# Local attention: logits of two row groups interleaved, and a tile's work spread over three steps

**Profile.** How to read it: one execution, slowest core, us unless ns; L and a number is a source line. 1 busy time by engine, 2 the same in 40 slices (tenths; PEclk the granted TensorE clock), 3 DMA queues, 4 the chain that set the end, 5 groups by cost and what they waited for, 6 DMA issues and landing times. The chain is left out here.

```text
span 1896.2 us, 49161 instructions
## 1 busy us (share of the span) xinstructions
PE 1780.6 (94%) x15940; PEld 1328.1 (70%) x15941; DVE 1433.9 (76%) x3546; ACT 1171.5 (62%) x3365; POOL 272.1 (14%) x506
## 2 busy tenths in 40 slices
PE   4989999999779999999999999999999999979997
PEld 2436777777556777777777777777777777767776
DVE  5984777777768888888888888888888888744445
ACT  1114888888527676777676767777677767633441
POOL 2212222121200100101001000010010000001552
PEclk9995999999859999999999999999999999989999
DMA  2007000000220100101001001010010100031224
GB/s 63 1 0 107 2 0 0 0 0 0 61 73 24 46 23 22 45 22 42 25 22 44 22 25 42 22 43 24 22 44 22 39 28 19 20 95 35 76 66 149
DMA packets 78964, 67.10 MB, mean 35 GB/s; under 512 B 15289, under 2 KB 67138, under 8 KB 78914
## 3 DMA queue, kind: packets, MB, share of 16 engines
q1 hardware_dynamic: 74562, 57.42, 10.3%
q0 software_dynamic: 4352, 9.05, 1.4%
HBM read 22.25 MB, written 18.25 MB: 21 GB/s over the span
## 5 line engine op out<-in xcount | busy, mean ns | idle before, releaser
L1331 DVE TENSOR_REDUCE smin<-psum 128x1 f32<-128x768 f32 (+7 forms) x512 | 369.0, 752 | 109.5 <-PE psum L1155 106.5
L1447 ACT ACTIVATE prob_long<-psum,smin 128x1024 f32<-128x1024 f32 (+3 forms) x256 | 243.8, 953 | 140.2 <-DVE smin L1331 140.1
L1171 PE MATMUL psum<-ident,prob_long 128*128 128x128 f32 x1664 | 235.9, 277 | 9.7 <-ACT probT_short L1456 9.3
L659 ACT ACTIVATE prob<-psum,smin 128x128 f32<-128x128 f32 x512 | 183.2, 385 | 89.2 <-DVE smin L608 89.2
L1171 PEld LDWEIGHTS psum<-ident,prob_long 128*128 128x128 f32 x1664 | 184.2, 141 | 37.8 <-issue 32.2
L1189 PE MATMUL psum<-probT_long,v 128*64 128x256 f32 (+1 forms) x1792 | 207.8, 371 | 0.0
L1456 ACT ACTIVATE probT_long<-psum 128x512 f32<-128x512 f32 x256 | 152.4, 595 | 87.7 <-PE psum L1171 85.5
L1340 DVE TENSOR_SCALAR prob_long<-prob_long,recip 128x1024 f32<-128x1024 f32 (+3 forms) x256 | 171.0, 668 | 9.1
L1189 PEld LDWEIGHTS psum<-probT_long,v 128*64 128x64 f32 x1792 | 122.9, 136 | 61.2 <-issue 16.4
L1152 PE MATMUL psum<-kh,qh 64*128 64x512 f32 (+3 forms) x768 | 157.2, 405 | 3.4 <-ACT prob_long L1447 2.1
L1347 DVE COPY probT_long<-psum 128x512 f32<-128x512 f32 (+3 forms) x256 | 124.8, 488 | 36.2 <-PE psum L1171 34.7
(11 more groups left out here) (247 smaller groups left out, 3656.8 us busy)
## 6 DMA issues: line engine op xcount, KB each, us to landing
xsb<-xT SPq DMA_DIRECT2D x33, 512.0 KB, 3.1
ws<-wqk SPq DMA_DIRECT2D x33, 256.0 KB, 2.3
rows_of_slots<-zero SPq DMA_DIRECT2D x9, 528.0 KB, 7.7
xg<-rows_of_slots SPq DMA_DIRECT2D x18, 264.0 KB, 2.6
rows<-rows_of_tokens SPq DMA_DIRECT2D x64, 64.0 KB, 1.8
yg<-results_of_tokens SPq DMA_DIRECT2D x16, 256.0 KB, 4.2
rows_of_tokens<-xn SPq DMA_DIRECT2D x8, 256.0 KB, 2.3
out_x<-x SPq DMA_DIRECT2D x8, 256.0 KB, 2.9
```

The source lines that it names most:

```text
L659: last = nc.scalar.activation(prob[:, h, :], bS[g % 2][:, (h % Q4) * P:(h % Q4 + 1) * P], ACT.Exp, bias=smin[:, h:h + 1], scale=-1.0, accu ...
L1171: last = nc.tensor.transpose(bank[:, (k - first) * P:(k - first + 1) * P], prob[j % 2][:, h, k * P:(k + 1) * P], core.ident[:])
L1331: nc.vector.tensor_reduce(smin[:, j, h:h + 1], logit_bank(j, h)[:, 0:n], AX.X, ALU.min).then_inc(smin_ready, 1)
L1447: nc.scalar.activation(prob[j % 2][:, h, 0:n], logit_bank(j, h)[:, 0:n], ACT.Exp, bias=smin[:, j, h:h + 1], scale=-1.0, accum_out=sums[:, ...
```

**Old kernel.**

- median of three runs: 1899.7 us
- the profiled execution: 1897.97 us, span 1896.2 us
- exponentials of the stage, first to last start: 153.0 to 498.2 us
- TensorE busy over the span: 1780.6 us (94%)
- VectorE: 1433.9 us (76%)
- ScalarE: 1171.5 us (62%)
- GpSimd: 272.1 us (14%)
- mean granted TensorE clock: 0.969

**Computes.**

```python
def _L0_attn_ref(x, w_qkv, w_out, b_out):
    ...
    logits = jnp.einsum('bnqhd,bnkhd->bhnqk', qb, kn) * scale
    ...
    rel = k_idx - W - q_idx
    win = (rel >= -pad) & (rel <= pad - 1)
    ...
    attn_local = jax.nn.softmax(jnp.where(valid[None, None], logits, NEG), axis=-1)
    out_local = jnp.einsum('bhnqk,bnkhd->bnqhd', attn_local, vn).reshape(B, N, H, Dh)
    kg = k[:, ::W]
    vg = v[:, ::W]
    attn_g = jax.nn.softmax(jnp.einsum('bnhd,bghd->bhng', q, kg) * scale, axis=-1)
    out_global = jnp.einsum('bhng,bghd->bnhd', attn_g, vg)
    return (out_local + out_global).reshape(B, N, C) @ w_out + b_out

xn = _layernorm(x, axis=-1)
x = x + _L0_attn_ref(xn, ...) + _L0_ffn_ref(xn, ...)
xn = _layernorm(x, axis=-1)
x = x + _L1_attn_ref(xn, ...) + _L1_ffn_ref(xn, ...)
```

**Change tried.** Four banks hold logits, one for each group. The logits of two groups (two sets of 32 rows) are made in one call, for each head two matmuls of one group and then two of the other. A tile's work is spread over three steps of the loop, and each engine has a new order; the output projection shares a bank with the values' output, the global logits share one with the value projection. GpSimd makes keys and queries first and signals them apart from the rest. The chained waits of VectorE become semaphores of their own.

```diff
...
-        bS, bP, bO, bV, bG, bY = core.bank[0:2], core.bank[2:4], core.bank[4], core.bank[5], core.bank[6], core.bank[7]
-        FRONT = 4
+        bS, bP, bO, bV = core.bank[0:4], core.bank[4:6], core.bank[6], core.bank[7]
+        bY, bG = bO, bV
+        FRONT = 2
...
                after(pool, s_done, NG * (it - 1))
+                cols = bass.ds(it * P, P)
+                wcols = bass.ds(it * P, KW)
+                nc.gpsimd.tensor_copy(kw[:, u, :], m.kT[:, wcols]).then_inc(front, 1)
+                nc.gpsimd.tensor_tensor(qe[:, u, :, :], bc(m.qT[:, cols], 1, Q0), bc(m.qmask4[:], 2, P), ALU.mult).then_inc(front, 1)
                 after(pool, v_done, it - 1)
                 after(pool, sg_done, it - 1)
-                cols = bass.ds(it * P, P)
-                wcols = bass.ds(it * P, KW)
-                nc.gpsimd.tensor_copy(xw[:, u, :], m.xnT[:, wcols]).then_inc(front, 1)
-                nc.gpsimd.tensor_copy(qt[:, u, :], m.qT[:, cols]).then_inc(front, 1)
-                nc.gpsimd.tensor_copy(kw[:, u, :], m.kT[:, wcols]).then_inc(front, 1)
-                nc.gpsimd.tensor_tensor(qe[:, u, :, :], bc(m.qT[:, cols], 1, Q0), bc(m.qmask4[:], 2, P), ALU.mult).then_inc(front, 1)
+                nc.gpsimd.tensor_copy(xw[:, u, :], m.xnT[:, wcols]).then_inc(front_x, 1)
+                nc.gpsimd.tensor_copy(qt[:, u, :], m.qT[:, cols]).then_inc(front_x, 1)
...
-            def slot(it, u, g):
-                if g == 3 and live(it - 2):
-                    dve.wait_ge(x_done, it - 1)
+            def stats(it):
+
+                dve.wait_ge(x_done, it + 1)
+                emit_tile_stats(nc, core.x, m.st, it)
+
+            def step(it, u):
+
                 if live(it):
-                    smallest(it, u, g)
-                old = entered(it, u, g, 1)
-                if live(old[0]):
-                    normalise(*old)
-                if g == 1 and live(it):
+                    smallest(it, u, 0)
+                if live(it - 1):
+                    normalise(it - 1, 1 - u, 2)
+                if live(it):
+                    smallest(it, u, 1)
+                if live(it - 1):
+                    normalise(it - 1, 1 - u, 3)
+                if live(it):
                     global_shift(it)
-                if g == 2 and live(it - 2):
+                    normalise(it, u, 0)
+                    smallest(it, u, 2)
+                    smallest(it, u, 3)
+                    normalise(it, u, 1)
+                if live(it - 2):
                     add(it - 2)
-                if g == 3 and live(it - 2):
-                    emit_tile_stats(nc, core.x, m.st, it - 2)
-                if g == 3 and live(it):
+                if live(it):
                     global_normalise(it)
-            run(dve, slot, chain.start)
+                if live(it - 2):
+                    stats(it - 2)
+            run(dve, step)
 
...
-            def slot(it, u, g):
-                if g == 0 and live(it - 2):
+            def step(it, u):
+
+                if live(it - 1):
+                    exps(it - 1, 1 - u, 2)
+                if live(it - 2):
+                    evict(it - 2, u, 3)
+                if live(it - 1):
+                    exps(it - 1, 1 - u, 3)
+                    keep_global(it - 1, 1 - u)
+                if live(it):
+                    exps(it, u, 0)
+                if live(it - 1):
+                    evict(it - 1, 1 - u, 0)
+                if live(it - 2):
                     keep_output(it - 2)
-                if g == 3 and live(it):
+                if live(it - 1):
+                    evict(it - 1, 1 - u, 1)
+                if live(it):
+                    exps(it, u, 1)
+                if live(it - 1):
+                    evict(it - 1, 1 - u, 2)
+                if live(it):
+                    global_exp(it)
                     keep_values(it, u)
-                if live(it):
-                    exps(it, u, g)
-                old = entered(it, u, g, TURN)
-                if live(old[0]):
-                    evict(*old)
-                if g == 0 and live(it - 1):
-                    keep_global(it - 1, 1 - u)
-                if g == 2 and live(it):
-                    global_exp(it)
-            run(act, slot, peel=4)
+            run(act, step)
 
...
-                after(pe, gpT_ready, it)
+                pe.wait_ge(gs_ready, it + 1)
                 for w in range(2):
                     last = nc.tensor.matmul(bV[:, w * C:(w + 1) * C], xw[:, u, w * W:w * W + P], m.wv[:], start=True, stop=True)
                 last.then_inc(v_done, 1)
 
             def global_logits(it, u):
-                after(pe, gs_ready, it)
+                pe.wait_ge(front_x, 2 * (it + 1))
+                after(pe, gpT_ready, it)
                 nc.tensor.matmul(bG[:, 0:H0 * G0], qt[:, u, :], kg[:, bass.ds(it // TB, 1)].rearrange("p b h g -> p (b h g)"),
                                  start=True, stop=True).then_inc(sg_done, 1)
 
...
                     last = nc.tensor.transpose(bV[:, f * P:(f + 1) * P], gpn[:, f * P:(f + 1) * P], core.ident[:])
                 last.then_inc(gpT_done, 1)
 
-            def logits(it, u, g):
-                if g == 0:
+            def logits(it, u, a):
+
+                if a == 0:
                     pe.wait_ge(front, FRONT * (it + 1))
-                after(pe, exp_done, NG * it + g - 1)
+                after(pe, exp_done, NG * (it - 1) + 2 * a + 2)
                 rows = m.mask[:, bass.ds((it // 2) % (TB // 2) + u, 1), :].broadcast_to([P, Q4, P])
-                nc.tensor.matmul(bS[g % 2][:].rearrange("p (h k) -> p h k", h=Q4), core.identb[:], rows, start=True, stop=False,
-                                 skip_group_check=True)
+                for g in (2 * a, 2 * a + 1):
+                    nc.tensor.matmul(bS[g][:].rearrange("p (h k) -> p h k", h=Q4), core.identb[:], rows, start=True, stop=False,
+                                     skip_group_check=True)
                 for h in range(Q4):
-                    for w in range(2):
-                        last = nc.tensor.matmul(bS[g % 2][w * W:(w + 1) * W, h * P:(h + 1) * P], qe[32 * g:32 * g + 32, u, h, w * W:(w + 1) * W],
-                                                kw[32 * g:32 * g + 32, u, w * W:w * W + P], start=False, stop=True, skip_group_check=True)
-                last.then_inc(s_done, 1)
+                    for g in (2 * a, 2 * a + 1):
+                        part = slice(32 * g, 32 * g + 32)
+                        for w in range(2):
+                            last = nc.tensor.matmul(bS[g][w * W:(w + 1) * W, h * P:(h + 1) * P], qe[part, u, h, w * W:(w + 1) * W],
+                                                    kw[part, u, w * W:w * W + P], start=False, stop=True, skip_group_check=True)
+                        if h == Q4 - 1:
+                            last.then_inc(s_done, 1)
 
             def turn(it, u, g):
                 pe.wait_ge(p_ready, NG * it + g + 1)
...
 
                 pe.wait_ge(vp_ready, it + 1)
                 pe.wait_ge(pT_out, NG * (it + 1))
-                after(pe, oT_ready, it)
+                after(pe, x_done, it)
                 for w in range(2):
                     for g in range(NG):
                         for j in range(Q4):
...
 
                 pe.wait_ge(gpT_ready, it + 1)
                 pe.wait_ge(oT_ready, it + 1)
-                after(pe, x_done, it)
                 for f in range(2):
                     nc.tensor.matmul(bY[:, 0:C], gpT[:, u, f, :], vgw[:, bass.ds(it // TB, 1), f, :].rearrange("p b c -> p (b c)"),
                                      start=(f == 0), stop=False)
                 nc.tensor.matmul(bY[:, 0:C], oT[:], m.w_outp[:], start=False, stop=True).then_inc(y_done, 1)
 
-            def slot(it, u, g):
+            def step(it, u):
+
                 if live(it):
-                    logits(it, u, g)
-                old = entered(it, u, g, TURN)
-                if live(old[0]):
-                    turn(*old)
-                if g == 0 and live(it - 1):
+                    logits(it, u, 0)
+                if live(it - 1):
                     global_turn(it - 1)
-                if g == 1 and live(it):
+                    turn(it - 1, 1 - u, 0)
+                if live(it - 2):
+                    values(it - 2, u)
+                if live(it - 1):
+                    turn(it - 1, 1 - u, 1)
+                if live(it):
                     global_logits(it, u)
-                if g == 1 and live(it - 2):
+                    logits(it, u, 1)
+                if live(it - 1):
+                    turn(it - 1, 1 - u, 2)
+                if live(it - 2):
                     project(it - 2, u)
-                if g == 2 and live(it):
+                if live(it):
                     local_values(it, u)
-                if g == 3 and live(it - 1):
-                    values(it - 1, 1 - u)
-            run(pe, slot, peel=4)
+                if live(it - 1):
```

(30 more changed lines are left out.)

**Forecast.** TensorE was taken to bound each local attention tile, then ScalarE at 9.3 us: 1.3 us saved on 32 tiles, 42 us, with 3 us from the slow-clock stretch offset by longer fill and drain; 1858 us, range 1842 to 1888.

**Effect.** The edit saved 3.6% of the run time.

| | before | after |
|---|---|---|
| median | 1899.76 us, 4 runs (1897.59 to 1900.13) | 1829.29 us, 4 runs (1829.0 to 1832.36) |
| ratio to before | | 0.9635, interval 0.962 to 0.965 |
| span of the profiled execution | 1896.2 us | 1827.1 us |
| start of a tile to the next, seventh to last tile | 10.45 us | 8.57 us |

The change makes the kernel 70 us faster (3.65% by the ratio, which is taken over the means of the runs).

A forecast was written before the change was run, and what follows sets the result against it.

The forecast's parts named there:

- a tile limited by ScalarE: Local attention stage: ScalarE's untouched 8.98 us plus 0.3 us of remaining waits, 9.3 us a tile, saving 1.3 us a tile.
- the stretch at slow clock: Start of the local attention stage, where TensorE binds harder: the change saves some 3 us more there.
- Four matmuls at once: Logit matmuls on TensorE: four in the array take 34 ns each, so a tile's 64 fall from 4.1 to 2.2 us.
- the interleaving alone: Logits on TensorE: interleaving two groups of 32 rows lets four small matmuls, not two, be in the array at once.
- 0.3 us for new waits: ScalarE in the local attention stage: some waits stay under the new order, say 0.3 us a tile.
- TensorE would need 8.5 us a tile: Local attention stage: with the logit matmuls shortened, TensorE needs some 8.5 us a tile and the path passes to ScalarE.
- way to the other side: Local stage: row groups do not overlap, TensorE keeps 10.2 us, new waits add 0.3 us a tile; 1909 us; slower had chance 0.10.

**Why the prediction was too cautious.**

The forecast was 1858 us, the measurement 1829.3 us. The direction and the mechanism at large held: TensorE was the limit of the stage, the logits were half of its work, the change shortens them, and the limit passes to ScalarE. Two terms of the sum failed: a tile limited by ScalarE was put at 9.3 us and took 8.57, and the stretch at slow clock was to give 3 us and gave 14.7.

**The main cause.** With the new order kept and a mask matmul set between the two groups, so that they cannot overlap, a tile took 10.15 us and the kernel 1890.0 us (ratio 0.9957). With both masks first and the two groups back to back, one after the other, it was 8.90 us and 1841.7 us. Interleaved, as in the change, 8.57 us and 1829.3 us. So nearly all of the 70 us comes from TensorE's shorter time for the same logit matmuls, 2.67 us for two groups with their masks against 2.05 and 1.56. Each against the kernel before, measured next to it, the new order with its banks gains 0.4% (ratio 0.9957), the groups back to back 2.4% more (0.9721), interleaving the last 0.9% (0.9635); by the tiles that is 0.30, 1.25 and 0.33 of the 1.88 us. Of the 61 us between the run with the mask and the change, the steady tiles make 47.5 and a shorter stretch at slow clock 7.6. Interleaving cut more of TensorE's work than those 0.33 us: from 8.90 to 7.99 us a tile, but from 8.57 us on ScalarE is the limit.

**Four matmuls at once take 34 ns each, 2.2 us a tile** (the prediction, from the matmuls by the values). Right in size: 64 matmul records a tile take 2 x 1.03 = 2.06 us, 32 ns each. They start in rounds of 109 ns with four in each, where before there were two. The page "TensorE: Matmul & The Clock Gate" of the Trainium skill says in Part 3 that matmuls placed on different groups of rows and of columns run at the same time in one array, and that a weight load overlaps a running matmul only where the group of rows differs. The records agree with the first, rounds of 109 ns holding four; no run here isolates weight loads.

**The credit was given to the interleaving alone.** That was not right. Issued in turn but without a full matmul in between, the second group starts 321 ns before the first group's last matmul starts, so half of the rounds are shared without any interleaving. A second part is the fixed cost at each end of a run of small matmuls: the first starts 309 ns after its mask, though two masks start 215 ns apart, and the turn starts about 200 ns after the last of them, where a round takes 109. Two calls for four halve this. By these gaps that is (309 - 215) + (200 - 109) = 0.19 us a call saved, some 0.4 us a tile: an estimate from the records. With the four shared rounds of 109 ns it gives 0.63 us a call, and 2.67 - 2.05 = 0.62 us were measured. The page "TensorEngine Tiling (Array Packing)" of the Trainium skill says under "Key Properties" that changing the tiling mode drains the engine; these gaps would agree, but no run here tells a drain from another start cost.

**ScalarE would need 8.98 us and wait 0.3, so 9.3 us a tile.** This is the step that failed most. It measured 8.57 us, with no wait for the minima in mid-stage. 8.98 was the busy share times a tile of 10.63 us. That tile was one of two kinds: they take 10.27 and 10.63 us by turns, 10.45 on average, so 0.15 us of the 8.98 was a misread period. And a busy share counts each last instruction of a burst to its end, while the next can start earlier: exponentials in a burst are listed with 0.36 to 0.42 us before and with 0.64 to 0.95 us after the change, and start 0.34 us apart in both. The mean busy time of 0.845 x 10.45 = 8.83 us became 8.57 us once ScalarE worked without a break; that the ends of bursts make all of the difference is read from the records, not tested. The 0.3 us for new waits were not needed. That ScalarE does set the time now was shown by leaving out its row sums: the tile fell to 7.99 us, with TensorE at 99.99%. The page "TensorEngine Tiling (Array Packing)" of the Trainium skill says under "PSUM Bottleneck" that packing does not speed up the emptying of PSUM, and that after a fourfold speedup of TensorE the copy out of it may become the limit. The trace agrees in kind, with a smaller speedup (2.67 to 1.56 us): ScalarE, which reads logits and turned results from PSUM, was busy for 100.00 of 100 us. In size, 9.3 - 8.57 = 0.73 us times 32 tiles is 23 us of the miss; the misread period took back 0.18 x 32 = 6 us, as it had made the saving look larger. The rest of the 29 us is the next term.

**The slow-clock stretch at the stage's start adds 3 us.** It gave 14.7 us. TensorE was at half clock (1.2 of 2.4 GHz) for some 37 us at the stage's start before the change, while it was 100% busy, and for about 10 us after. Three tiles in that stretch took 15.6 to 16.5 us each before the change; the 3 us left no room for the stretch itself becoming shorter. Over four tile intervals behind the second start the loss against the steady tile was 16.2 us before, 8.9 us with the mask between the groups, 0 with the groups back to back and 1.3 us in the change. It does not follow TensorE's load alone: with the groups back to back TensorE had more work than in the change, and yet its clock was at 2.4 GHz from 154 us on, before the first exponentials. What starts and ends the stretch was not tested and stays open.

**TensorE would need 8.5 us a tile.** It needs 7.99. The 8.5 came from the misread tile too: 98.4% of 10.45 us is 10.3, less 1.9 for the logits 8.4, and the fixed costs of two calls saved, some 0.4 us, give 8.0. It cost the forecast nothing, since ScalarE ends later. (The prediction has two values for TensorE's need before the change, 10.4 here and 10.2 in its way to the other side.)

**The way to the other side** (groups of rows do not overlap, and the new waits lengthen the tile by 0.3 us, 1909 us) has a counterpart: with no overlap the new order took 10.15 us a tile, 0.30 us less than before, not more. The waits it adds (values behind the addition to x, value projection behind the global shift) are covered by other work.

**The order matters as a condition.** The same interleaved logits in the old order, with the same shared banks, made the kernel slower: 1951.7 us and 12.7 us a tile. Of the 57 us the banks and their waits alone make 26 (the old order with them, but with one group's logits at a time, took 1922.4 us). The rest comes with making two groups' logits at once in the slot in which VectorE and ScalarE need them: ScalarE waited up to 3.6 us, and TensorE, with gaps, was granted 0.84 of its clock on average. The new order spreads a tile over three steps, so that no engine waits for what has just been begun; together with GpSimd's new order, and after what its banks cost, this is worth 6.6 us while TensorE has all its work. Once that work has shrunk it is worth about 120 us (1951.7 against 1829.3 us), the lower clock of the slower kernel included.

**What to carry to other kernels.**

Small matmuls on different groups of rows should stand next to each other, without a full-array matmul in between: two thirds of the gain came from that, before any interleaving (1.25 of 1.88 us a tile). When one engine's work is cut, take the next limit from the pace of its instruction starts in a dense burst, since a busy share at 85% overstated it here by 0.26 us a tile. Reordering the engines alone gained 0.4%, packing the array alone, with the banks that it needs, lost 2.8%; both together gained 3.65%.

**What the runs showed of the hardware.**

- Two sets of logits issued one after the other on different 32 rows overlap by themselves: the second set's first matmul started 500 ns after the first set's first, which ran on to starts at 821 ns.
- The same matmuls with one full-array matmul moved in between the two sets take 0.62 us longer (2.67 against 2.05 us, masks included).
- TensorE that fell to 82% busy by waits between its pieces was granted 0.84 of its clock on average, by turns 2.4 and 1.2 GHz; in all other runs it had 1.00 in mid-stage, at over 92% busy.
- Exponentials of one burst on ScalarE start 0.34 us apart whether they are listed with 0.37 or with 0.78 us.
